# Two-batch adaptive-LayerNorm block, 16-head attention and a top-2-of-8 expert layer: experts visited batch by batch, the last expert layer transposed, batch 0 routed in the attention's tail

**Trace summary.** How to read it: one execution, slowest core, us unless ns; L and a number is a source line. 1 busy time by engine, 2 the same in 40 slices (tenths; PEclk the granted TensorE clock), 3 DMA queues, 4 the chain that set the end, 5 groups by cost and what they waited for, 6 DMA issues and landing times.

```text
span 468.1 us, 10176 instructions
## 1 busy us (share of the span) xinstructions
PE 426.7 (91%) x3798; PEld 188.6 (40%) x3798; DVE 402.1 (86%) x607; ACT 357.4 (76%) x547; POOL 129.9 (28%) x283
## 2 busy tenths in 40 slices
PE   2797699999899999999999999999999869999996
PEld 1443122222222222222222222222253757798895
DVE  4869499999989999999999999999965368788677
ACT  1543488998889988898989989899878327577882
POOL 5805867322331211222121211222121011123310
PEclk9978599999999999999999999999999788999999
DMA  5134000221302213122031230211000100000003
GB/s 153 27 45 66 1 5 8 36 29 19 38 10 37 29 16 38 16 31 36 13 37 21 27 39 12 36 23 23 7 4 5 39 0 11 18 18 19 6 1 90
DMA packets 20449, 12.75 MB, mean 27 GB/s; under 512 B 8073, under 2 KB 17329, under 8 KB 20401
## 3 DMA queue, kind: packets, MB, share of 16 engines
q1 hardware_dynamic: 17680, 11.11, 15.7%
q0 software_dynamic: 2432, 0.41, 0.6%
q10 hardware_dynamic: 288, 0.59, 0.4%
HBM read 3.37 MB, written 1.05 MB: 9 GB/s over the span
## 4 chain that ended last, share of the span: by engine, by line
PE 39%; DVE 33%; SPq 13%; DMA 4%; POOL 4%; issue 3%; ACT 3%; DVEq 0%; ACTq 0%; POOLq 0%
DVE tile_max L662 27%; PE ps L1098 9%; PE ps L982 8%; SPq L287 5%; PE ps L1109 5%; PE ps L968 5%; SPq L289 4%; PE ps L950 4%; DMA QS<-q_parts 3%; SPq L302 2%; PE ps L896 2%; ACT probs L569 2%; DMA x_sb<-in_L_attn_qkv_dram 1%; PE ps L1084 1%; PE ps L1032 1%
## 5 line engine op out<-in xcount | busy, mean ns | idle before, releaser
L662 DVE TENSOR_REDUCE tile_max<-ps 128x2 f32<-128x1024 f32 x256 | 296.4, 1216 | 17.1 <-PE ps L950 16.8
L569 ACT ACTIVATE probs<-ps 128x1024 f32<-128x1024 f32 x341 | 265.0, 808 | 37.1 <-PE ps L968 32.0
L982 PE MATMUL ps<-probs,VS 128*9 128x256 f32 x2048 | 143.7, 383 | 0.0
L968 PE MATMUL ps<-QS,KS 51*128 51x512 bf16 x512 | 136.5, 386 | 2.6 <-DVE bout_bc L755 1.1
L950 PE MATMUL ps<-KS,QS 48*128 48x512 bf16 x512 | 120.2, 393 | 12.5 <-DVE tile_max L662 3.6
L982 PEld LDWEIGHTS ps<-probs,VS 128*9 128x9 f32 x2048 | 39.5, 90 | 78.9 <-issue 52.1
L968 PEld LDWEIGHTS ps<-QS,KS 51*128 51x128 bf16 x512 | 34.3, 94 | 66.8 <-issue 34.6
L396 POOL DMA_DIRECT2D QS<-max_rows x64 | 35.7, 559 | 89.0 <-ACT max_rows L547 88.8
L950 PEld LDWEIGHTS ps<-KS,QS 48*128 48x128 bf16 x512 | 25.6, 94 | 80.8 <-DVE tile_max L662 46.5
L386 POOL TENSOR_TENSOR max_parts<-neg_max,zeros 128x8 bf16<-128x8 f32 x32 | 6.4, 198 | 131.8 <-DVE neg_max L669 131.8
L602 ACT ACTIVATE h2T<-ps,b2T 128x512 f32<-128x512 f32 x32 | 21.7, 690 | 17.0 <-PE ps L1098 16.9
(11 more groups left out here) (120 smaller groups left out, 285.0 us busy)
## 6 DMA issues: line engine op xcount, KB each, us to landing
attnT<-o_sb SPq DMA_DIRECT2D x128, 8.0 KB
KS<-k_parts SPq DMA_DIRECT2D x30, 48.0 KB
QS<-q_parts SPq DMA_DIRECT2D x30, 48.0 KB
x_sb<-in_L_attn_qkv_dram SPq DMA_DIRECT2D x4, 256.0 KB, 5.3
QS<-max_rows POOLq DMA_DIRECT2D x64, 3.0 KB, 2.1
w<-in_L_ffn_w_dram SPq DMA_DIRECT2D x16, 64.0 KB, 2.0
sums<-o_sb SPq DMA_DIRECT2D x64, 2.0 KB
out_dram<-xg SPq DMA_DIRECT2D x4, 256.0 KB, 2.4
```

The source lines that it names most:

```text
L569: nc.scalar.activation(probs[:, first % NH:first % NH + wide, :], ps[:, bank:bank + wide, :], ACT.Exp, scale=SCALE).then_inc(probs_rdy, wide)
L662: nc.vector.tensor_reduce(tile_max[:, (i // KT) % 4, i % KT, :], ps[:, bank:bank + 2, :], AX.X, ALU.max).then_inc(tile_done, 1)
L968: mm(ps[:, ST0 + h % 3, :], KS[r:r + ROWS, slot, kt * P:(kt + 1) * P], QS[r:r + ROWS, slot, half * HALF:(half + 1) * HALF], start=True, st ...
L982: ins = mm(ps[c * 32:c * 32 + D + 1, AV, 0:QW], VS[:, 2 * n + a, kt, 0:D + 1], probs[:, (2 * i + a) % NH, q * QW:(q + 1) * QW], start=(kt ...
```

**Old kernel.**

| what | before |
|---|---|
| median of 3 runs | 472.73 us |
| the profiled execution, its own time | 469.93 us |
| its span | 468.1 us |
| granted TensorE clock, mean | 0.96 |
| TensorE busy | 426.7 us (91%) |
| VectorE busy | 402.1 us (86%) |
| ScalarE busy | 357.4 us (76%) |
| GpSimd busy | 129.9 us (28%) |

**Task.**

```python
h = layernorm(x) * (1 + ca) + sa
x = x + ga * attention(h)                  # 16 heads of 8 channels
h = layernorm(x) * (1 + cb) + sb
# the expert layer, 8 experts of 128 -> 128 -> 128 -> 128
probs = softmax(h @ gate_w.T + gate_b)
_, topi = top_k(probs, 2)
onehot = one_hot(topi, E)
cw = einsum('bske,bsk->bse', onehot, probs[..., :K])
out = 0
for e in range(8):
    t = relu(h @ w1[e] + b1[e])
    t = relu(t @ w2[e] + b2[e])
    t = t @ w3[e] + b3[e]
    out = out + cw[..., e:e+1] * t
x = x + gb * out
```

**Patch.** A visit is one expert on one batch: 16 visits, batch 0's eight first, each with two groups of 512 tokens. TensorE issues the first layer of visit s+1, the second of visit s and the last of visit s-2 in turn, in separate PSUM banks. The last layer's product is turned: `w3g` is the weight operand and 512 tokens of `h2` move, so that channels are on the partitions, and PSUM sums the eight experts and the bias. VectorE multiplies `h2` by the routing weight before it; the weights reach all partitions by a store of `cwT` to DRAM and a broadcast load of 512 KB for each visit. At the end ScalarE copies the sums to SBUF, TensorE transposes them back and VectorE adds `x2`. Routing is done for each batch by itself, that of batch 0 in the attention's tail, as are its gate products and the first layer of visit 0; the split of the rows into parts goes to GpSimd, and the last head's rows are moved by GpSimd's queue.

```diff
+        cw_dram = nc.dram_tensor('cw_rows_dram', (NX, B * S), f32, kind='Internal').ap()
...
-        w12_parts = sb("w12_parts", [P, 2, 2, 2, O], f32r)
+        w12_parts = sb("w12_parts", [P, 3, 2, 2, O], f32r)
...
-        w3g = sb("w3g", [P, 2, B, O])
+        w3g = sb("w3g", [P, 4, O])
...
-            for e in range(2, NX):
-                body(e, e % 2)
+        VISITS = B * NX
+        BEHIND = 2
...
+        def tokens(v, j):
+            return slice((v % 2 * GB + j) * W, (v % 2 * GB + j + 1) * W)
+        def h2(v, j):
+            if v % 4 < 2:
+                return h2T[:, tokens(v, j)]
+            return k_parts[:, v % 4 - 2, j * 2 * W:(j + 1) * 2 * W].bitcast(f32)
+        def cw_rows(v):
+            return q_parts[:, v % 3, :].bitcast(f32)
+        def cwT_bank(g):
+            return (4, 5, 7, 6)[g]
...
+            def next_weights(v):
+                sp.wait_ge(w_split, v - 1)
+                raw_weights(v)
+                sp.wait_ge(w3_rdy, v - 1)
+                raw_last(v)
...
+            def all_rows(v):
+                b, e = visit(v)
+                if v >= 3:
+                    sp.wait_ge(h2_scaled, 2 * (v - 3) + 2)
+                if e == 0:
+                    sp.wait_ge(cwT_rdy, GB * (b + 1))
+                    sp.dma_start(cw_dram[:, b * S:(b + 1) * S], cwT[:, b * S:(b + 1) * S]).then_inc(cw_out, 16)
+                    sp.wait_ge(cw_out, 16 * (b + 1))
+                sp.dma_start(cw_rows(v), cw_dram[e, b * S:(b + 1) * S].partition_broadcast(P)).then_inc(cw_all[v % 3], 16)
+            sp.wait_ge(stack_in[(PAIRS - 1) % SLOTS], stacks_landed(PAIRS - 1))
+            for v in range(VISITS):
+                all_rows(v)
+                if v >= 2 and v + 3 < VISITS:
+                    next_weights(v + 3)
...
+                if v >= 3:
+                    pool.wait_ge(h2_mm, 2 * (v - 3) + 2)
...
+            def split_rows(g):
+                pool.wait_ge(hT_rdy, G + g + 1)
+                link(nc.gpsimd.tensor_tensor(x_parts[:, 0, cols(g)], hT[:, cols(g)],
+                                             zeros[:, 0:1].to_broadcast([P, W]), ALU.add))
+                nc.gpsimd.tensor_tensor(x_parts[:, 1, cols(g)], hT[:, cols(g)], x_parts[:, 0, cols(g)].bitcast(f32),
+                                        ALU.subtract).then_inc(x_split, 1)
+            def last_rows():
+                h, g = H - 1, G - 1
+                pool.wait_ge(o_rdy, ROUNDS)
+                nc.gpsimd.dma_start(sums[h * CH:(h + 1) * CH, g, :],
+                                    o_sb[2 * 32 + D:3 * 32 + D + 1:32, (ROUNDS - 1) % 2, :]).then_inc(last_in, 16)
+                for q in range(2):
+                    at = g * HALF + q * QW
+                    nc.gpsimd.dma_start(attnT[h * D:(h + 1) * D, at:at + QW],
+                                        o_sb[(2 + q) * 32:(2 + q) * 32 + D, (ROUNDS - 1) % 2, :]).then_inc(last_in, 16)
...
-            expert_loop(pool, expert)
+            for g in range(GB):
+                split_rows(g)
+            last_rows()
+            split_weights(3)
+            rstd_of(GB, G)
+            weights(4)
+            split_rows(GB)
+            rstd_of(GB + 1, G)
+            weights(5)
+            split_rows(GB + 1)
+            for v in range(6, VISITS):
+                weights(v)
...
                     exponentials(6 * j, 2)
                 if j == 0:
...
+            def sums_out(g):
+                act.wait_ge(h3_mm, 2 * (g // GB * NX + NX - 1) + g % GB + 1)
+                nc.scalar.copy(hT[:, cols(g)], ps[:, 4 + g, :]).then_inc(accT_rdy, 1)
...
+            hidden1(0, 0)
+            hidden1(0, 1)
+            for s in range(VISITS):
+                if s + 1 < VISITS:
+                    hidden1(s + 1, 0)
+                hidden2(s, 0)
+                if s == 0:
+                    gate_columns(0)
+                if s == 2:
+                    modulate(GB, G, free_bank(GB), 3, 4)
+                if s + 1 < VISITS:
+                    hidden1(s + 1, 1)
+                hidden2(s, 1)
+                if s == 3:
+                    modulate(GB + 1, G, free_bank(GB + 1), 3, 4)
+                if s == 4:
+                    route_exponent(1)
+                if s == 6:
+                    gate_columns(1)
+                if s == NX + BEHIND:
+                    sums_out(0)
+                    sums_out(1)
+            sums_out(2)
+            sums_out(3)
...
-            def split_rows(g):
-                dve.wait_ge(hT_rdy, G + g + 1)
-                link(nc.vector.tensor_copy(x_parts[:, 0, cols(g)], hT[:, cols(g)]))
-                nc.vector.tensor_tensor(x_parts[:, 1, cols(g)], hT[:, cols(g)], x_parts[:, 0, cols(g)].bitcast(f32),
-                                        ALU.subtract).then_inc(x_split, 1)
...
+            def weigh(v, j):
+                dve.wait_ge(h2_rdy, 2 * v + j + 1)
+                if j == 0:
+                    dve.wait_ge(cw_all[v % 3], 16 * (v // 3 + 1))
+                nc.vector.tensor_tensor(h2(v, j), h2(v, j), cw_rows(v)[:, j * W:(j + 1) * W],
+                                        ALU.mult).then_inc(h2_scaled, 1)
...
+            def add_back(g):
+                dve.wait_ge(back_mm, g + 1)
+                nc.vector.tensor_tensor(y_out[:, tiles(g), :], ps[:, 4 + g, :].rearrange("p (t e) -> p t e", t=GT),
+                                        x2[:, tiles(g), :], ALU.add).then_inc(out_rdy, 1)
+            route_logits(0)
+            route_first(0)
+            route_second(0)
             reciprocals(GB)
             normalise(GB)
-            for g in EARLY:
-                split_h1(0, g)
-            residual(GB)
-            reciprocals(GB + 1)
-            normalise(GB + 1)
-            residual(GB + 1)
-            for g in LATE:
-                ln_norm(x2, g, G)
-            for g in LATE:
-                split_rows(g)
...
-            split_h1(1, GB)
-            link(nc.vector.tensor_tensor(r_b[:, :, :], r_b[:, :, :], logits[:, :, 0:1].to_broadcast(wide), ALU.mult))
-            link(nc.vector.tensor_tensor(pr[:, :, :], pr[:, :, :], logits[:, :, 1:2].to_broadcast(wide), ALU.mult))
-            nc.vector.tensor_tensor(cw[:, :, :], r_b[:, :, :], pr[:, :, :], ALU.add).then_inc(cw_rdy, 1)
-            for g in range(GB + 1, G):
-                split_h1(1, g)
...
-            def accumulate(e, g, dst):
-                dve.wait_ge(exp_mm, e * G + g + 1)
-                if e >= 1:
-                    dve.wait_ge(acc_rdy, e * G + g + 1)
-                for t in range(GT):
-                    at = g * GT + t
-                    ins = nc.vector.scalar_tensor_tensor(dst[:, at, :], ps[:, 4 + g, t * P:(t + 1) * P],
-                                                         cw[:, at, e:e + 1], x2[:, at, :], ALU.mult, ALU.add)
-                ins.then_inc(acc_rdy, 1)
...
-            for g in range(G):
-                accumulate(0, g, x2)
-            for g in range(G):
-                dve.wait_ge(b3_mm, g + 1)
-                dve.wait_ge(acc_rdy, g + 1)
-                nc.vector.tensor_tensor(x2[:, tiles(g), :], ps[:, 4 + g, :].rearrange("p (t e) -> p t e", t=GT),
-                                        x2[:, tiles(g), :], ALU.add).then_inc(acc_rdy, 1)
-            expert_loop(dve, expert)
-            for g in range(G - 1):
-                accumulate(NX - 1, g, y_out)
-            dve.wait_ge(acc_rdy, NX * G)
-            for t in range(GT):
-                at = (G - 1) * GT + t
-                dve.wait_ge(exp_mm, NX * G + t)
-                ins = nc.vector.scalar_tensor_tensor(y_out[:, at, :], ps[:, t, 0:P], cw[:, at, NX - 1:NX],
-                                                     x2[:, at, :], ALU.mult, ALU.add)
-            ins.then_inc(acc_rdy, 1)
+            split_h1(0, 0)
+            split_h1(0, 1)
+            for s in range(VISITS + 1):
+                if s + 1 < VISITS:
+                    split_h1(s + 1, 0)
+                if s >= 1:
+                    weigh(s - 1, 0)
+                if s == 0:
+                    residual(GB)
+                if s == 1:
+                    normalise(GB + 1)
+                if s == 2:
+                    residual(GB + 1)
+                if s == 3:
+                    ln_norm(x2, GB + 1, G)
+                if s == 5:
+                    route_first(1)
+                if s + 1 < VISITS:
+                    split_h1(s + 1, 1)
+                if s >= 1:
+                    weigh(s - 1, 1)
+                if s == 0:
+                    reciprocals(GB + 1)
+                if s == 1:
+                    ln_norm(x2, GB, G)
+                if s == 4:
+                    route_logits(1)
+                if s == 5:
+                    route_second(1)
+                if s == NX + BEHIND + 1:
+                    add_back(0)
+                    add_back(1)
+            add_back(2)
+            add_back(3)
...
+            def first_layer(v, j):
...
+                ins.then_inc(h1_mm, 1)
+            def second_layer(v, j):
...
```

(220 more changed lines are left out.)

209 lines of the change are left out of this document (99 added, 110 removed).

**Effect.** New time over old: 1.0113, so slower.

| what | before | changed |
|---|---|---|
| median (16 runs each, taken together) | 471.79 us | 477.96 us |
| range | 469.91 to 473.59 | 472.72 to 480.17 |
| ratio changed / before | | 1.0113, interval 1.0083 to 1.0142 |
| profiled execution, own time | 469.93 us | 472.91 us |
| its span | 468.1 us | 471.0 us |

The change makes the kernel 1.1% slower, by 6.2 us between the medians. The profiled execution is one of the shortest of the changed kernel, so its trace is read together with that of a later, typical one (478.27 us, the first experiment). A ratio here leaves out executions more than 1.5% above the shortest of the same kernel, such as the one of 480.17 us.

The account below looks back on a forecast made before the run. TensorE was taken to bound the kernel from about 362 us on. Gains of 11.1 + 2.3 less 1.9 and 4.5 made 7.0 us, giving 465.7 us; predicted 465.5 us, range 457.5 to 471.5.

Parts of the forecast that it names:

- Nearly all of that should be filled: Before the loop: batch 0's eight visits, ahead of batch 1's needs, fill nearly all of 11.1 us idle time and low clock.
- The loop gains nothing: In the expert loop: the turned last layer streams the same number of columns through TensorE, so no gain.
- The end shortens by 2.3 us: After the last product: copy, transposes, addition and store take about 4.7 us instead of 7.0, a gain of 2.3 us.
- the sixteen transposes back: Transposing the turned sums back was charged as a loss of about 1.9 us, estimated from the loop's product durations.
- A wait of 4.5 us for the routing weights by way of DRAM: Before the first splits: VectorE waits for batch 0's some 6 us DRAM trip; with TensorE's lost clock, 4.5 us lost.
- The visits as a chain with waits between them: Rival, ScalarE, VectorE, TensorE in the visits: 0.6 us lost in each of 16, about 475.5 us; slower had chance 0.10.

Follow-up runs that it names:

- the first experiment: The changed kernel run once more, with nothing edited, for a second trace: 478.27 us, span 476.2 us, granted clock 0.949.

**Why the prediction was wrong.**

465.5 us were predicted, in 457.5 to 471.5, and 0.78 for faster; the changed kernel takes 477.96 us (median), 1.1% more than the 471.79 us before.

**The main cause.** TensorE, which works in order, is made to stand twice in the new loop for batch 1's side work: 4.8 us in step 3 (step s is the turn in which it issues the first layer of visit s+1) for VectorE's normalised rows of batch 1's second group, and 4.2 us in step 6 for batch 1's routing weights, while products of batch 0 that lie behind them in the queue are ready or nearly so. With only these two pieces of side work, and what hangs on them, put one to one and a half steps later (and GpSimd's small reciprocal standard deviation ahead of a scaling that waits for a buffer), the kernel took 470.86 us, at 0.9949 of the kernel before instead of 1.0113: 7.7 us come from placement alone, and 7.5 us between the spans of two traces whose clock falls alike in the attention's tail. The first move alone, which took the 4.8 us wait away, gave 4.8 us (4.3 between such traces). On top of it the second gave 2.9 (3.2). By itself the second gave 3.0 us by the ratios but nothing between such traces (476.4 against 476.2 us), so its share alone isn't shown.

The Trainium skill, "PSUM — Partial Sum Buffer", section "Engine vs sequencer instructions", says that the queues of ScalarE, VectorE and GpSimd are strict first in, first out, and that products start and finish in program order. The traces agree: TensorE stands for 4.2 us before transposes whose result is needed three steps later, and GpSimd computed the second group's reciprocal standard deviation at 389.6 us, 6 us after its input was there, behind a scaling and a split of rows.

**"Nearly all of that should be filled": the step that failed.** The prediction counted 11.1 us of idle time and low clock in four stretches before the loop, and took it that eight visits of batch 0 would fill them. The work was there, but nothing lets an engine take it out of turn. The measured stage, 360 to 424 us, has 12.2 us of idle time against 7.6 before, and the same 6.9 us lost to the clock: 19.1 us against 14.4. Even with both pieces moved it has 6.6 and 4.3 us, 10.9 in all, so 3.5 us were won where 11.1 were forecast. What failed is that the amount of independent work was counted, and not, for each queue, what stands at its head while a wait is open. The code shows it without a run: the second group's LayerNorm on VectorE comes after the split of the visit whose first layer TensorE issues in the same step, so its transposes could not be ready there. In the trace VectorE came past that split and the multiplication behind it only at 390.05 us, 1.9 us after TensorE had begun to stand; GpSimd, which was held by a buffer in use until 386 us, added 0.99 us. The LayerNorm itself took 1.9 us.

**The loop gains nothing: right.** One expert on both batches takes 9.0 us, 9.03 before; the turned last layer is 0.86 us for 512 tokens, four times 3.44 against 3.57 us.

**The end shortens by 2.3 us: right.** 4.8 us from the last product to the end of the span, 7.0 before. The 1.9 us that the prediction charged for the sixteen transposes back counted half of them twice: eight took 0.87 us in the loop, and the other eight lie within the 4.8 us.

**A wait of 4.5 us for the routing weights by way of DRAM: the step was wrong, the size near by luck.** The way took 5.4 us from the store's issue to the landing of the first load, near the 6 us forecast, but VectorE waited only 1.85 us of it, and TensorE at most 0.1 us behind that. What TensorE lost there, 2.1 us of standing in 368 to 376 us and 1.8 us by a clock of 0.89 to 384, has another source: ScalarE copies the transposed routing weights ahead of the activations of visit 1, VectorE's split waits for these, and its reciprocal for batch 1's second group, which TensorE waits for, stands behind the split and ahead of the load's wait. In the traces of two edited kernels the wait for the load did reach TensorE, with 0.5 us (batch 1's routing weights transposed later) and 2.1 us (the sum products of the attention's tail apart). A load of 512 KB took 3.8 us and was hidden from the second on.

**The clock in the attention's tail: not in the prediction.** In most executions the changed kernel runs at a mean clock of 0.949 and takes about 478 us, in the others at 0.958 to 0.963 and 472.7 to 476.5 us. A trace of the first kind has a clock of 0.74 in 340 to 350 us, behind 0.6 us of waiting for VectorE's reciprocals of batch 0's softmax sums, and loses 4.2 us more to the clock than one of the second kind, which waits as long. The kernel before has two such levels too, with most executions near 0.951 and its shortest, 468.15 us, at 0.963; between the shortest ones the change still costs 4.6 us (472.72 us), so this is at most 1.6 of the 6.2 us between the medians. With batch 0's two products that spread the softmax sums put apart again, as in the kernel before, this fall was gone from the trace, but another appeared 15 us later, and the time hardly changed (476.55 us, 1.0084 of before). Why the clock falls in one execution and not in the next stays open.

**The visits as a chain with waits between them, the other side that was named:** not so. Its 475.5 us lie near the 477.96 measured by luck: from 424 to 466 us TensorE is busy without a gap, and the loss is at two places, not 0.6 us in each of 16 visits.

**GpSimd beside VectorE** was the rival cause in the experiments, with the loads of 512 KB. The Trainium skill, "SBUF — State Buffer", section "Who interferes with whom", says that a VectorE instruction with two inputs in SBUF contends with a GpSimd instruction that reads SBUF. The trace agrees: the split of `h1` took 799 ns on average instead of 686, and 1.47 us where GpSimd split rows at the same time. This costs VectorE about 3.6 us over 32 splits, but VectorE has the slack: in the loop it waits 17 us for ScalarE in 417 to 466 us. With both pieces of side work later and the sum products apart, and contention and loads left in, the kernel took 467.65 us in four executions, 0.9891 of the kernel before (0.9821 to 0.9960).

**What to carry to other kernels.**

Before counting idle time as won by more independent work, go through the queue of each in-order engine and write down, for each piece of side work, when its last input is there and when its result is first needed; place it in between, not at the first. Here one step of distance ended the first wait; for the second, half a step beyond the routing still left 2.1 us. If a short trace and the median differ by more than 1%, look for the difference in the granted clock first, and don't take a gain in one trace's clock for a gain in the median.

**What the runs showed of the hardware that was not expected.**

- Two executions of one kernel with the same waits differ by 5.2 us, 4.2 of them in granted clock: 0.74 against 1.00 in 340 to 350 us, for one, behind the same waits (TensorE busy 1.10 and 1.11 us of 336 to 338).
- A float32 product of 512 tokens with the last layer's weights takes 0.86 us at full clock, 0.43 us for each of its two instructions; four of 128 columns took 0.89 us (3.57 us for sixteen). The bias product with only 8 rows takes 1.05 us, no less, and the last-layer product behind it 1.06.
- Low clock was there at once behind the longest stop: after 4.8 us of standing, four transposes took 1.11 us where they had taken 0.44, and 390 to 396 us ran at 0.61; with the wait gone, at 1.00.
